# Attention with another split of the rests and of the gate weights between the vector engines

## The edit

POOL takes the rests of blocks 0, 2, 4 and 6 of every head; before it took 0, 1 and 3. For the gate weights ScalarE scales W in place in float32; POOL casts it to WH and, two blocks later, subtracts for WL. Before, ScalarE wrote WH directly and VectorE scaled and subtracted in one instruction. The places move too: ScalarE's part from blocks 4 and 6 of heads 1 to 4 to block 5 of head 0, blocks 3 and 7 of heads 1 to 3 and block 3 of head 4. On POOL `scale_o` now follows the rest of block 2, and `v_parts` that of block 4.

```diff
-POOL_J = (0, 1, 3)
+POOL_J = (0, 2, 4, 6)
+W_AT = {(0, 5): 0, (1, 3): 1, (1, 7): 2, (2, 3): 3, (2, 7): 4, (3, 3): 5, (3, 7): 6, (4, 3): 7}
 # ScalarE
-            def w_head(k):
+            def w_scale(k):
-                nc.scalar.activation(WH[:, k, :], w_in_stage[:, k, :], ACT.Copy, scale=W_UP).then_inc(w_hi, 1)
+                nc.scalar.activation(w_in_stage[:, k, :], w_in_stage[:, k, :], ACT.Copy, scale=W_UP).then_inc(w_up, 1)
...
-                    if 1 <= cur <= 4 and j in (4, 6):
-                        w_head(2 * (cur - 1) + j // 2 - 2)
+                    if (cur, j) in W_AT:
+                        w_scale(W_AT[cur, j])
 # POOL
+            def w_head(k):
+                pool.wait_ge(w_up, k + 1)
+                nc.gpsimd.tensor_copy(WH[:, k, :], w_in_stage[:, k, :]).then_inc(w_hi, 1)
+            def w_rest(k):
+                pool.wait_ge(w_hi, k + 1)
+                nc.gpsimd.tensor_tensor(WL[:, k, :], w_in_stage[:, k, :], WH[:, k, :], ALU.subtract).then_inc(w_lo, 1)
             def head(prev, cur, nxt):
-                late = [j for j in POOL_J if j >= 3]
-                for j in POOL_J:
-                    if j == late[0] and prev is not None:
+                for j in range(TB):
+                    if j == 3 and prev is not None:
                         scale_o(prev)
-                    p_rest_pool(cur, j)
-                    if j == late[0] and nxt is not None:
+                    if j in POOL_J:
+                        p_rest_pool(cur, j)
+                    elif (cur, j - 2) in W_AT:
+                        w_rest(W_AT[cur, j - 2])
+                    if (cur, j) in W_AT:
+                        w_head(W_AT[cur, j])
+                    if j == 4 and nxt is not None:
                         v_parts(nxt)
+                if (cur, TB - 1) in W_AT:
+                    w_rest(W_AT[cur, TB - 1])
 # VectorE
-            def w_rest(k):
-                if k == 0:
-                    dve.wait_ge(wq_pool, NH - 1)
-                dve.wait_ge(w_hi, k + 1)
-                nc.vector.scalar_tensor_tensor(out=WL[:, k, :], in0=w_in_stage[:, k, :], scalar=W_UP, in1=WH[:, k, :],
-                                               op0=ALU.mult, op1=ALU.subtract).then_inc(w_lo, 1)
...
-                    if j in (0, TB - 1) and 2 <= cur <= 5:
-                        w_rest(2 * (cur - 2) + j // (TB - 1))
```

More of the change, by code:

```diff
@@ L281, in build @@
         olo_rdy, o_free, o_done, o_sum = (sem(n) for n in ("o_rest", "o_free", "o_done", "o_summed"))
-        w_ld, w_hi, w_lo = sem("w_loaded"), sem("w_head"), sem("w_rest")
+        w_ld, w_up, w_hi, w_lo = sem("w_loaded"), sem("w_upscaled"), sem("w_head"), sem("w_rest")
         xo_ld = sem("own_x_loaded")
```

## The computation

```python
# layer 0, on xn = groupnorm(x): mixing over channels, 8 heads, T = 1024, f = 64
xr  = einsum('bcft,hc->bhft', xn, w_in)              # also the values v
q,k = split(einsum('bct,dc->bdt', xr, w_qk))
attn = softmax((q @ k.T + rel_bias[buckets]) * f**-0.5)
x   = x + einsum('bhft,ch->bcft', attn @ v, w_out)
# layer 1, on c = groupnorm(x)
gated = c * sigmoid(c @ W.T + b)
x   = x + where(abs(gated) < threshold, 0, gated)
```

## Baseline

| | |
|---|---|
| time, median of 3 runs | 560.63 us (560.40 to 560.99) |
| span of the profiled execution, slowest core | 558.1 us (cores 555.4 to 558.1); its own time is not listed apart |
| busy, share of the span | PE 85%, DVE 71%, ACT 55%, POOL 38% |
| chain that ended last, by engine | PE 56%, DVE 29%, ACT 6%, issue 5% |
| POOL rests of the probabilities (L919) | 24, 2348 ns each |
| DVE rests of the probabilities (L1143) | 40, 1291 ns each |
| DVE subtractions of the gate weights (L1168) | 8, 1224 to 2175 ns |
| ACT heads of the gate weights (L795) | 8, 1040 ns each |

### Its profile

The page is one execution under the profiler, slowest core; times in us unless marked ns, Lnnn a source line. Parts: engine busy times, 40 slices in busy tenths (PEclk is TensorE's granted clock), DMA queues, the critical chain, the costliest instruction groups (busy, mean ns, idle before and its releaser), DMA issues.

```text
span 558.1 us, 8493 instructions; the slowest of 8 cores (555.4 to 558.1 us)
## 1 busy us (share of the span) xinstructions
PE 474.9 (85%) x3318; PEld 253.1 (45%) x3318; DVE 397.3 (71%) x585; ACT 309.7 (55%) x455; POOL 213.3 (38%) x138
## 2 busy tenths in 40 slices
PE   1959565779989897989898879669999999999996
PEld 0324233336565554545464557523444444444444
DVE  1578979989798898999989865897664444444324
ACT  3576714756768575858666686584343333333222
POOL 2544805524262524243434431013444444444122
PEclk9879787989999898989999999969999999999999
DMA  7999606980101010201001710000111111111111
GB/s 216 344 335 323 208 1 62 295 309 2 23 2 22 1 22 0 24 1 14 9 1 15 240 65 1 0 1 0 58 56 40 55 39 56 39 56 39 56 58 57
DMA packets 19848, 43.90 MB, mean 79 GB/s; under 512 B 7888, under 2 KB 8912, under 8 KB 18784
## 3 DMA queue, kind: packets, MB, share of 16 engines
q1 hardware_dynamic: 19232, 39.17, 23.6%
q10 hardware_dynamic: 576, 4.19, 2.4%
HBM read 34.93 MB, written 8.42 MB: 78 GB/s over the span
## 4 chain that ended last, share of the span: by engine, by line
PE 56%; DVE 29%; ACT 6%; issue 5%; DMA 2%; ACTq 1%; DVEq 0%; POOL 0%; SPq 0%
PE ps L719 29%; DVE area L1038 5%; DVE area L1143 4%; PE ps L540 4%; DVE mxp L1126 4%; PE ps L564 3%; PE ps L611 3%; ACT area L825 3%; PE ps L587 2%; PE ps L588 2%; PE ps L693 2%; DMA xT<-x 2%; DVE area L1117 2%; DVE area L1115 2%; PE ps L592 2%
## 5 line engine op out<-in xcount | busy, mean ns | idle before, releaser
L719 PE MATMUL ps<-area,WH 128*128 128x512 f16 (+1 forms) x528 | 152.9, 373 | 1.3 <-DVE area L1271 1.3
L919 POOL TENSOR_TENSOR area<-area 128x1024 f16<-128x1024 f32 x24 | 56.3, 2348 | 135.4 <-ACT area L825 135.4
L719 PE MATMUL ps<-area,WL 128*128 128x512 f16 (+1 forms) x264 | 98.4, 373 | 0.0
L825 ACT ACTIVATE area<-area 128x1024 f16<-128x1024 f32 x64 | 67.8, 1059 | 43.0 <-PE ps L613 42.5
L1126 DVE TENSOR_REDUCE mxp<-ps 128x1 f32<-128x512 f32 x128 | 82.7, 684 | 12.3 <-PE ps L567 10.5
L815 ACT ACTIVATE area<-ps 128x512 f32<-128x512 f32 x128 | 71.7, 596 | 18.0 <-PE ps L592 11.7
L719 PEld LDWEIGHTS ps<-area,WH 128*128 128x128 f16 x528 | 51.4, 98 | 61.1 <-DVE area L1271 2.7
L967 POOL TENSOR_TENSOR yT<-xrT,xT 128x512 f32<-128x512 f32 (+1 forms) x32 | 40.0, 1251 | 82.0 <-DVE xrT L1287 82.0
L611 PE MATMUL ps<-area 128*128 128x129 f16 x512 | 59.1, 222 | 8.2 <-DVE xrT L1156 6.6
L564 PE MATMUL ps<-area 112*128 112x512 f16 x128 | 49.8, 394 | 17.1 <-DVE area L1117 11.1
L1285 DVE TENSOR_TENSOR xrT<-area,yT 128x512 f32<-128x512 f32 (+1 forms) x33 | 29.7, 900 | 45.4 <-ACT yT L882 44.7
(11 more groups left out here) (159 smaller groups left out, 789.8 us busy)
## 6 DMA issues: line engine op xcount, KB each, us to landing
xT<-x SPq DMA_DIRECT2D x16, 1024.0 KB, 14.9
out<-yT SPq DMA_DIRECT2D x31, 256.0 KB, 2.5
xT<-W SPq DMA_DIRECT2D x2, 2048.0 KB, 20.4
xT<-x_own SPq DMA_DIRECT2D x4, 1024.0 KB, 24.6
xT<-x_own ACTq DMA_DIRECT2D x4, 1024.0 KB, 11.5
WL<-w_qk SPq DMA_DIRECT2D x1, 1792.0 KB, 16.3
area<-bias_vectors SPq DMA_DIRECT2D x16, 96.0 KB, 3.9
area<-bias_vectors SPq DMA_DIRECT2D x16, 48.0 KB, 4.6
```

The source lines that it names most:

```text
L719: mm = pe.matmul(bank(n % 4)[:, 0:z - a], wp[:, k, e * P:(e + 1) * P], gp[s][:, k, a:z], start=(k == 0 and l == 0), stop=(k == TB - 1 and ...
L825: nc.scalar.activation(Phi[j % 2], P32[j % 2], ACT.Copy).then_inc(hi_done, 1)
L919: nc.gpsimd.tensor_tensor(Plo[j % 2], P32[j % 2], Phi[j % 2], ALU.subtract).then_inc(lo_pool, 1)
```

## Expected

In attention, TensorE waits once a head on a serial relay through ScalarE and VectorE, where VectorE's delays are paid in full. Sum: 560.6 - 9.9 - 2 + 2.5 + 1 = 552.2 us; expected 552, between 547 and 559 us.

## On the chip

Run time went up by 2.0%.

The changed kernel takes 572.16 us (median of 4 executions, 571.11 to 573.13) against 560.73 us before: ratio 1.0201, 95% interval 1.0187 to 1.0216. It is slower by 11.4 us; I had forecast 552 us. The slowest core of the profiled execution spans 570.0 us, before 558.1.

A forecast was written before the change was run, and what follows sets the result against it.

The forecast's parts named there:

- One 1.2 us rest fewer on VectorE in each head: Attention heads, VectorE: fewer, evenly spread rests free some waits of the maximum products, 2 us gained over all of them.
- the 2.48 us of a subtraction: Relay between heads: 30.77 us with VectorE's subtraction, 28.29 without; about half the delay itself, the rest slower TensorE products.
- The last head, sized at 1 us: Last head: output scaling about 2.1 us later behind block 2's rest, VectorE's two fewer rests returning half; 1 us lost.
- The 9.9 us of the subtractions: Relays of heads 2 to 5: removing VectorE's gate-weight subtraction gives back at most 4 x 2.48 = 9.9 us.
- The 2.5 us set aside in the prediction for POOL's overlaps: Attention heads: POOL's added rest, casts and subtractions stretch VectorE's two-source work by overlap; 2.5 us lost.
- The rival named, POOL's queue too long for block 6: Heads 1 to 4: block 6's rest comes after ScalarE wants its buffer, VectorE stretched; near 565 us; slower given 0.11.

## Review

### Why the prediction was wrong

The kernel became 11.4 us slower, 572.16 against 560.73 us, where 552 us was forecast.

**Main cause: the new split of the rests.** The times of single differences are given here as the median span over the cores with a mean granted clock above 0.92. Made alone, with the gate weights left as they were, giving POOL blocks 0, 2, 4 and 6 instead of 0, 1 and 3 took it from 557.6 to 573.0 us, 15.4 us more. Moving the gate weights alone took it to 555.6, 2.0 less. The whole change is at 567.0. The two parts do not add (15.4 - 2.0 is 13.4, measured 9.4): on top of the split, moving the gate weights won 6.0 us, not 2.0.

Inside heads 1 to 5 most of it was lower clock. With the split alone they took 160.2 us on one core, 8.8 more than before; TensorE waited for 2.2 us of that and was busy for 6.6 us more with the same products. Another core of the same execution kept the clock of the kernel before (0.94 in heads 2 to 5, against 0.89 to 0.90) and took 152.4 us for the same heads.

The step of the prediction that failed is "One 1.2 us rest fewer on VectorE in each head, and rests spread evenly, should free some of the waits of the maximum products: I put 2 us on all of them." It counted VectorE's work and not where it stands. The prediction did see that a longer wait slows TensorE's products, and put half of the 2.48 us of a subtraction on that, but it asked this of no other wait. Once a head TensorE, ScalarE and VectorE work one after the other on q and k of the next head (the relay). After it VectorE has a burst of maximum reads, each of which frees a bank that TensorE wants next; before, the rest of block 1 was POOL's, and the first VectorE rest came after four reads. Now it comes after one. TensorE waits 0.82 us there and its granted clock falls: 0.57 in the 8 us that follow in head 1, where before it was 1.00, with 48 products done instead of 81. VectorE was idle for 19.8 us before maximum reads, not 12.3, and for 13.6 us before rests, not 4.2: the 10.4 us of rests saved became waiting. In the changed kernel, moving this one rest behind three reads, and nothing else, gave back 2.4 us (564.5), so it is a shown part of the cause, but not the larger.

**The last head, sized at 1 us, cost 4.2.** Here and above a head runs from mark to mark, the start of ScalarE's copy of the previous head's output. The mechanism was right: POOL's scaling of head 6 now stands behind the rest of block 2, and TensorE's transposes wait for it; it begins 6.22 us behind the mark of that head instead of 3.77, 2.45 us later, where "about 2.1" was said. Two things were missed. VectorE's two saved rests, taken as returning half of the 2.1 us, returned nothing that the trace shows: the transposes started late by the whole delay. And after the longer wait TensorE ran at half clock, its eight transposes in 1.69 us against 1.09, with the products behind them slower too (granted clock 0.58 over 2.3 us, then 0.82 over 4). Scaling before that rest, in the last head alone, made it 28.69 us instead of 33.48 and took the cores from 567.0 to 562.0. This is the largest single piece shown. It belongs to the split, for with the split alone the scaling stood there too and the last head took 34.17 us.

**The 9.9 us of the subtractions came in one head of four.** The prediction took 2.48 us for each of the four subtractions of VectorE that stood in a relay. About that much came where nothing replaced one: the head from mark 4 to mark 5 went from 30.78 to 28.47 us. With the old split it and the next did so (28.02 and 28.22 us on one core; 29.3 and 29.6 on its three neighbours). With the new split the next head, as free, took 31.73 us instead of 30.77, at a granted clock of 0.89 instead of 0.94. And in the relays into heads 2, 3 and 4 the new places put POOL's cast and subtraction, one right behind the other, and VectorE's first copy there took 2.08 us, not 0.28. The 2.5 us set aside in the prediction for POOL's overlaps in all heads were too little: head 1, whose relay was free before, lost 2.5 to 4.0 us with the gate weights moved alone. With the casts at blocks 3 and 5 only, the copy took 0.28 us again in the relays into heads 2 to 5 and head 1 came from 33.9 to 29.3 us, yet the sum stayed (566.2 against 567.0): POOL's subtractions for block 5 now held the copy for 1.95 us in the relays into heads 1 and 6. So what moving the gate weights is worth with the old split is 2.0 us, not 9.9.

**The rival named, POOL's queue too long for block 6, is not what happened.** It had ScalarE wait for the rest of block 6 in heads 1 to 4. In head 2 the rest of block 6 ended at 208.99 us, and ScalarE, which waits for it ahead of the next head's first exponential, was held by TensorE's projection until 209.22 us. The slower outcome came by another way than the one named; the stretching of VectorE, which that rival had too, is the part of it that came true. Its 565 us was nearer to the outcome than the forecast, but not by its main mechanism.

**What stays open.** The three single differences together (rest of block 1 later, scaling first in the last head, casts at blocks 3 and 5 only) end at 558.2 us: they take back 8.8 of the 9.4 us. What remains to the 555.6 us of the old split is 2.6 us. Two relays are still held by a subtraction of POOL in that kernel, and its head 5, with one of them, takes 31.91 us where heads 2 to 4 take 29.85; these 2.1 us would be most of the 2.6, but no run without it was made. Something of the split may remain too: head 4, with no held copy in either kernel, takes 29.85 us against 28.02 to 29.36 with the old split. Nor is it known why the clock fell on one core and not on another of the same execution, or in head 5 and not in head 4. Of the split alone only the whole was run; the rest of block 1, the scaling and the other moved rests were not put back one by one from there.

### What to carry to other kernels

An in-order engine that feeds another's banks has places where its work is free and places where it isn't: price a move by what stands behind it at its new place, not by the busy time that it saves. The wait that it makes for TensorE costs twice if the granted clock falls after it. Work taken off VectorE onto POOL has to be kept out of the same serial stretch, or it blocks VectorE from there, as here, where a copy of 0.28 us took 2.08.

### What the runs showed of the hardware

Small waits of TensorE, which was busy for 0.40 of the microsecond from 156 us on, were followed by half the granted clock until about 163 us; the kernel before, busy all through that microsecond and otherwise alike ahead of it (2.34 and 2.35 us of 4), stayed at full clock. The Trainium skill, "TensorE: Matmul & The Clock Gate", section "What's actually happening", has the clock at either half or full rate; the trace agrees, with products of 512 columns starting every 0.43 us or every 0.22. With the split alone two cores of one execution differed in this: 31.96 us for a head at a granted clock of 0.89 and 30.84 us at 0.94, with TensorE idle for 3.42 and 3.50 us. A POOL subtraction of 2.13 us held a VectorE copy of 0.28 us for 2.08 us, and with the old split a rest of VectorE went from 1.22 to 2.12 us beside POOL. In the changed kernel the gate-weight cast on POOL took 1.03 to 1.24 us and its subtraction 2.12 to 2.14, where VectorE's scale and subtraction took 1.22 to 2.18 in one.
